# Dequantising all feed-forward weights ahead of the first chunk's scores, in bursts over two pairs of PSUM banks

### Which function is being tuned?

```python
def _dequant(qw, qz, sc, g_idx):
    wq = qw[:, None, :] >> shifts[None, :, None] & NIB          # 8 values in a word, along rows
    zq = (qz[:, :, None] >> shifts[None, None, :] & NIB) + 1.0   # one row for 128 input rows
    return sc[g_idx] * (wq - zq[g_idx])

def _L0_xattn_ref(q, k, v, Wq, bq, Wk, bk, Wv, bv, interference, amp, Wo, bo):
    # heads 16, sub-heads 4, depth 8; each projection is mixed by the interference matrix
    qh, kh, vh = interfere(proj(q, Wq, bq)), interfere(proj(k, Wk, bk)), interfere(proj(v, Wv, bv))
    scores = jnp.einsum('bhqdm,bhkdm->bhqkm', qh, kh) / math.sqrt(dk)
    weights = jax.nn.softmax(scores, axis=3)
    out = jnp.einsum('bhqkm,bhkdm->bhqdm', weights, vh)
    return out.reshape(b, s, dm) @ Wo.T + bo

x = x + _L0_xattn_ref(_layernorm(x), ctx, ctx, ...)
w_gu, w_d = _dequant(gate/up: 512 x 2752), _dequant(down: 1376 x 512)
gate, up = split(_layernorm(x) @ w_gu)
x = x + (silu(gate) * up) @ w_d
```

### What was edited?

- All 35 pieces are dequantised before the first chunk's queries are projected, in five bursts of 6, 6, 8, 10 and 10 ticks that stand after the scales, after the first and second weight's splitting, and after the key and value projections. The slices of the first chunk are left empty.
- Pieces alternate between two pairs of banks, and the stages of a piece are spread over more ticks (product three ticks after the integers instead of one, low half five instead of three).
- The conversion to bfloat16 of the even pieces moves from ScalarE to GpSimd.
- The tables of gate/up scales and zero points are made "wide": loaded over 128 and 32 partitions, split there on VectorE, and then laid out as rows by 16 small transfers. Before, they were made on 96 (or 4) partitions of 2752 values.
- The reordering of Wo moves from VectorE to ScalarE; the one-hot masks move from GpSimd to VectorE, the one for the down weights (96 x 1376) between the second burst and the second weight.
- The loads are put in another order, and the scales of the quantised weights are computed ahead of the others.

```diff
-TICKS = ND + 3
-FIRST_SLOT = 2
-TICK_ENDS = [0] * FIRST_SLOT + [TICKS * (k + 1) // (SLICES - FIRST_SLOT) for k in range(SLICES - FIRST_SLOT)]
-def ticks(slot):
-    return range(TICK_ENDS[slot - 1] if slot else 0, TICK_ENDS[slot])
+TICKS = ND + 5
+PLACES = ["scales", "w0", "w1", "keys", "values"]
+TICKS_AT = {"scales": 6, "w0": 6, "w1": 8, "keys": 10, "values": 10}
...
-            if first:
-                for i in range(2, len(PIECES)):
-                    e.wait_ge(S["d_int"], units_before(i - 1))
-                    load_piece(e, i)
...
+            load_w(e, 1)
+            e.dma_start(scw, sc_gu.rearrange("g (r n) -> (g r) n", r=32)).then_inc(S["scw_loaded"], 16)
+            e.dma_start(zraww[0:32, :], qz_gu.rearrange("g (r n) -> (g r) n", r=8)).then_inc(S["zw_loaded"], 16)
...
+            load_w(e, 2)
+            e.dma_start(gidx_gu[0:96, :].bitcast(I32), gi_gu.partition_broadcast(96)).then_inc(S["gi_loaded"], 16)
+            load_w(e, 0), load_w(e, 3)
+            for c in range(4):
+                load_ctx_max(e, c)
+            e.wait_ge(S["sc_zeroed"], 2)
+            e.wait_ge(S["wide_ready"], 1)
+            for i in range(PARTS):
+                for g in range(GROUPS_GU):
+                    e.dma_start(sc3_gu[32 * i + g:32 * i + g + 1, :], sc3w[32 * g:32 * g + 32, i, :]).then_inc(S["sc_table"], 16)
+            e.wait_ge(S["zwide_ready"], 1)
+            for g in range(GROUPS_GU):
+                e.dma_start(z_gu[g:g + 1, :], zw[8 * g:8 * g + 8, :]).then_inc(S["z_table"], 16)
+            for c in range(4, NCHUNK):
+                load_ctx_max(e, c)
             e.dma_start(cin, c_d[0]).then_inc(S["ctx_loaded"], 16)
             e.dma_start(xin, x_d[0]).then_inc(S["x_loaded"], 16)
             load_piece(e, 0)
             load_piece(e, 1)
...
             e.dma_start(bo_row[:, :], bo.partition_broadcast(P)).then_inc(S["bo_loaded"], 16)
+            for i in range(2, len(PIECES)):
+                load_next_piece(e, i)
...
+        def load_next_piece(e, i):
+            e.wait_ge(S["d_int"], units_before(i - 1))
+            load_piece(e, i)
...
+            e.wait_ge(S["fold_evicted"], 4)
+            for t in range(TILES):
+                pe_transpose_tile(e, -1, f"cT{t}", cin, S["ctx_loaded"], 16)
+            pe_ticks(e, "scales")
+            pe_ticks(e, "w0")
+            pe_ticks(e, "w1")
+        def pe_ticks(e, place):
+            for n in ticks(place):
+                pe_dequant(e, n - 2)
+        def dq_banks(n):
+            return (JB[0], JB[1]) if n % 2 == 0 else (GB, UB)
...
+            reached(e, S["d_w"], n - 1)
+            e.matmul(scale[0:m, 0:cols], hot[0:64 + groups, pick], sc3[0:64 + groups, c0:c0 + cols], start=True, stop=True)
+            e.matmul(diff[0:m, 0:cols], hot[0:groups, pick], z[0:groups, c0:c0 + cols], start=True, stop=False)
+            e.wait_ge(S[f"d_conv{n % 2}"], n // 2 + 1)
+            e.matmul(diff[0:m, 0:cols], ident16[0:m, 0:m], wbf[n % 2][0:m, 0:cols], start=False, stop=True).then_inc(S["d_gathered"], 1)
...
-                e.wait_ge(S["fold_evicted"], 4)
-                for t in range(TILES):
-                    pe_transpose_tile(e, -1, f"cT{t}", cin, S["ctx_loaded"], 16)
                 e.wait_ge(S["wlo_done"], 1)
                 e.wait_ge(S["t_lo"], t_at(-1, "cT1"))
             pe_project(e, 1, 0, AB[0], cxT)
             pe_project(e, 1, 1, AB[1], cxT)
             if first:
+                pe_ticks(e, "keys")
                 e.wait_ge(S["wlo_done"], 2)
                 for t in range(TILES):
                     pe_rows(e, 2, t, AB[2 + t], cxT, S["proj_done"])
+                pe_ticks(e, "values")
+                e.wait_ge(S["qk_evicted"], 2)
                 for i in range(TILES):
                     pe_transpose_tile(e, -1, f"xT{i}", xln, S["xln_ready"], i + 1)
                 e.wait_ge(S["wlo_done"], 3)
                 e.wait_ge(S["t_lo"], t_at(-1, "xT1"))
+                e.wait_ge(S["d_w"], ND)
...
+                if w == 3:
+                    act_permute(e)
...
             act_whi(e, 0)
             act_hi(e, -1, "cT0"), act_hi(e, -1, "cT1")
+            act_ticks(e, "scales")
+            act_ticks(e, "w0")
             act_whi(e, 1)
+            act_ticks(e, "w1")
...
+        def act_permute(e):
+            e.wait_ge(S["w_loaded3"], 16)
+            for g in range(KB):
+                for hh in range(2):
+                    for j in range(2):
+                        for a in range(2):
+                            at = (4 * hh + 2 * j + a) * 64
+                            ins = e.activation(wop[g][:, at:at + 64].rearrange("p (i q d) -> p i q d", i=KB, q=2),
+                                               ap(wraw[3][:, g], 0, P, 64 * hh + 32 * a + j, [(128, KB), (2, 2), (4, 8)]), ACT.Copy)
+            ins.then_inc(S["wo_permuted"], 1)
+        def act_ticks(e, place):
+            for n in ticks(place):
+                if n % 2:
+                    dequant_conv(lambda out, src: e.activation(out, src, ACT.Copy), e, n)
+                act_dequant_scaled(e, n - 2)
+                act_dequant_hi(e, n - 4)
...
-            if first:
-                for n in ticks(k):
-                    act_dequant(e, n)
...
                 act_whi(e, 2)
+                act_ticks(e, "keys")
             else:
                 act_hi(e, c, "x2T0"), act_hi(e, c, "x2T1")
             act_qk(e, c, 1, 1, 1)
             if first:
                 act_whi(e, 3)
-                act_scale_part(e, 1)
                 act_v_hi(e, c)
+                act_ticks(e, "values")
                 e.wait_ge(S["wlo_done"], 3)
                 act_hi(e, -1, "xT0"), act_hi(e, -1, "xT1")
-                act_scale_part(e, 2)
...
+            dve_tables(e)
+            dve_zeros_d(e)
+            for i in range(4):
+                w = WORDER[i]
                 e.wait_ge(S[f"w_loaded{w}"], 16)
-                if i == 3:
-                    for g in range(KB):
-                        for hh in range(2):
-                            for j in range(2):
-                                for a in range(2):
-                                    at = (4 * hh + 2 * j + a) * 64
-                                    ins = e.tensor_copy(wop[g][:, at:at + 64].rearrange("p (i q d) -> p i q d", i=KB, q=2),
-                                                        ap(wraw[3][:, g], 0, P, 64 * hh + 32 * a + j, [(128, KB), (2, 2), (4, 8)]))
-                    ins.then_inc(S["wo_permuted"], 1)
                 e.tensor_reduce(MX[:, w:w + 1], wraw[w], mybir.AxisListType.XY, ALU.max, apply_absolute_value=True).then_inc(S["wmax_done"], 1)
-            e.wait_ge(S["bias_evicted"], 1)
...
-            e.wait_ge(S["sc_loaded"], 32 * PARTS)
-            e.tensor_reduce(MX[0:GROUPS_GU, 8:9], scgu[0:GROUPS_GU, :], AX_X, ALU.max, apply_absolute_value=True)
-            e.tensor_reduce(MX[0:GROUPS_D, 9:10], scd[0:GROUPS_D, :], AX_X, ALU.max, apply_absolute_value=True)
+                if i == 1:
+                    e.wait_ge(S["bias_evicted"], 1)
...
+            dve_hot_gu(e)
...
+            dve_ticks(e, "scales")
             dve_wlo(e, 0)
             dve_lo(e, -1, "cT0"), dve_lo(e, -1, "cT1")
+            dve_ticks(e, "w0")
+            dve_hot_d(e)
             dve_wlo(e, 1)
+            dve_ticks(e, "w1")
...
+        def dve_tables(e):
...
+            e.tensor_copy(ident16[:, :], ident[:, :]).then_inc(S["ident16_ready"], 1)
+            e.wait_ge(S["scw_loaded"], 16)
+            e.tensor_reduce(MXQ[:, 0:1], scw, AX_X, ALU.max, apply_absolute_value=True)
+            link(e, e.tensor_copy(sc3w[:, 0, :], scw))
+            link(e, e.tensor_tensor(restw, scw, sc3w[:, 0, :], ALU.subtract))
+            link(e, e.tensor_copy(sc3w[:, 1, :], restw))
+            e.tensor_tensor(sc3w[:, 2, :], restw, sc3w[:, 1, :], ALU.subtract).then_inc(S["wide_ready"], 1)
+            e.wait_ge(S["zw_loaded"], 16)
+            for k in range(8):
+                ins = e.tensor_scalar(ap(zintw, 0, 32, k, [(8, ZW)]), zraww[0:32, :], 4 * k, 15,
+                                      ALU.logical_shift_right, ALU.bitwise_and)
+            link(e, ins)
+            e.tensor_scalar(zw[0:32, :], zintw[0:32, :], -1.0, -1.0, ALU.mult, ALU.add).then_inc(S["zwide_ready"], 1)
+            e.wait_ge(S["sc_loaded"], 16 * PARTS)
+            e.tensor_reduce(MXQ[0:GROUPS_D, 1:2], scd[0:GROUPS_D, :], AX_X, ALU.max, apply_absolute_value=True).then_inc(S["maxq_ready"], 1)
+        def dve_hot_gu(e):
+            e.wait_ge(S["gi_loaded"], 16)
+            h, g, raw = hot_fg[0:96, :], hot_gg[0:96, :], gidx_gu[0:96, :].bitcast(I32)
+            link(e, e.tensor_copy(h, raw))
+            link(e, e.tensor_scalar(g, h, 0.0, float(GROUPS_GU), ALU.is_lt, ALU.mult))
+            link(e, e.tensor_tensor(h, h, g, ALU.add))
+            link(e, e.tensor_scalar(h, h, 0.0, float(GROUPS_GU - 1), ALU.max, ALU.min))
+            e.tensor_scalar(hot_gu[0:96, :], h, GM[0:96], None, ALU.is_equal).then_inc(S["hot_ready"], 1)
```

(153 more changed lines are left out.)

60 lines of the change are left out of this document (26 added, 34 removed).

### Where does the old version spend its time?

One profiled execution on the slowest core, in us unless ns is written; L12 is line 12 of the kernel. 1 busy time (PEld: TensorE's weight loads), 2 busy tenths in 40 slices (PEclk: granted clock), 3 DMA queues, 4 the chain that ended last, 5 costly groups with the idle time before them and its releaser, 6 DMA issues.

```text
span 904.6 us, 23874 instructions
## 1 busy us (share of the span) xinstructions
PE 772.6 (85%) x9953; PEld 562.3 (62%) x9953; DVE 510.2 (56%) x1013; ACT 438.3 (48%) x806; POOL 326.8 (36%) x290
## 2 busy tenths in 40 slices
PE   5306457766799999999999999999999999999898
PEld 5303323322278857876787778677857885787484
DVE  6987745554465646655574556456645663644421
ACT  1426355676365526662555455454635462655120
POOL 6732324555314530543064114412431352144220
PEclk9758655565599999999999999999999999999999
DMA  8900113222101011002100110011001100010000
GB/s 248 292 23 1 50 32 89 69 56 63 32 25 28 3 49 50 3 3 71 28 2 14 60 28 3 13 60 28 2 21 52 28 2 25 3 27 3 24 1 23
DMA packets 20702, 36.98 MB, mean 41 GB/s; under 512 B 3374, under 2 KB 7602, under 8 KB 20592
## 3 DMA queue, kind: packets, MB, share of 16 engines
q1 hardware_dynamic: 20604, 35.48, 13.5%
HBM read 26.56 MB, written 4.19 MB: 34 GB/s over the span
## 4 chain that ended last, share of the span: by engine, by line
PE 67%; DVE 15%; ACT 8%; issue 6%; DMA 2%; SPq 1%; DVEq 0%; ACTq 0%; POOL 0%
PE bank L511 16%; PE bank L526 13%; PE bank L482 9%; PE bank L492 9%; PE bank L644 4%; DVE nmf L1166 4%; PE bank L638 3%; PE bank L661 3%; ACT arena L849 3%; PE bank L619 2%; PE bank L459 2%; DVE arena L1094 2%; DMA arena<-in_L_xattn_Wo 2%; DVE arena L985 2%; PE bank L443 2%
## 5 line engine op out<-in xcount | busy, mean ns | idle before, releaser
L511 PE MATMUL bank<-arena,WGU 128*128 128x256 f16 (+1 forms) x2112 | 247.0, 274 | 1.4 <-DVE arena L709 1.4
L511 PEld LDWEIGHTS bank<-arena,WGU 128*128 128x128 f16 (+1 forms) x2112 | 206.2, 100 | 27.5 <-DVE arena L709 1.6
L1368 POOL TENSOR_TENSOR arena<-arena 128x512 f16<-128x512 f32 x128 | 147.0, 1173 | 190.5 <-ACT arena L856 190.5
L482 PE MATMUL bank<-arena,WT 128*128 128x256 f16 x768 | 91.3, 281 | 40.4 <-DVE arena L709 39.1
L526 PE MATMUL bank<-WD,arena 128*128 128x512 f16 (+1 forms) x528 | 121.1, 379 | 0.0
L849 ACT ACTIVATE arena<-bank,small 128x512 f32<-128x512 f32 x128 | 89.1, 776 | 58.3 <-PE bank L644 58.3
L1355 POOL TENSOR_TENSOR arena<-arena 128x512 f16<-128x512 f32 (+1 forms) x48 | 51.7, 1077 | 172.2 <-ACT arena L829 172.2
L482 PEld LDWEIGHTS bank<-arena,WT 128*128 128x128 f16 x768 | 76.9, 101 | 54.6 <-issue 43.1
L492 PE MATMUL bank<-WT,arena 128*128 128x512 f16 x384 | 88.0, 387 | 1.8 <-DVE arena L707 1.8
L526 PEld LDWEIGHTS bank<-WD,arena 128*128 128x128 f16 (+1 forms) x528 | 49.4, 98 | 53.2
L1166 DVE TENSOR_REDUCE nmf<-bank 128x8 f32<-128x512 f32 x128 | 79.4, 682 | 4.4 <-PE bank L619 4.2
(11 more groups left out here) (157 smaller groups left out, 1068.8 us busy)
## 6 DMA issues: line engine op xcount, KB each, us to landing
arena<-in_L_ffn_qweight_gu SPq DMA_DIRECT2D x8, 688.0 KB, 5.4
arena<-arena SPq DMA_DIRECT2D x32, 144.0 KB, 3.0
WT<-in_ctx SPq DMA_DIRECT2D x8, 512.0 KB, 15.1
arena<-in_ctx SPq DMA_DIRECT2D x8, 512.0 KB, 3.7
arena<-in_x SPq DMA_DIRECT2D x8, 512.0 KB, 3.6
out_y<-arena SPq DMA_DIRECT2D x16, 256.0 KB, 2.1
arena<-in_L_ffn_qweight_down SPq DMA_DIRECT2D x10, 256.0 KB, 3.4
arena<-in_L_xattn_Wk SPq DMA_DIRECT2D x1, 1024.0 KB, 6.6
```

Source lines behind the costliest of these rows:

```text
L482: mm = e.matmul(jb[:, g2 * TOK:(g2 + 1) * TOK], WT[:, w, sp, kb, g * P:(g + 1) * P], src[:, mp, kb, :], start=(n == 0), stop=(n == 11))
L511: mm = e.matmul(pb[0:m, i * TOK:(i + 1) * TOK], WGU[:, sp, kb, half * INTER + fb * P:half * INTER + fb * P + m], x2T[:, mp, kb, :], start= ...
L1368: e.tensor_tensor(phl[:, a, 1, :], pring[:, a, :], phl[:, a, 0, :], ALU.subtract).then_inc(S["p_lo"], 1)
```

### How long did it take before?

| what | value |
|---|---|
| device time, median of 3 (range) | 905.43 us (904.95 to 906.18) |
| the profiled execution, its own time / span of its trace | 906.32 us / 904.6 us |
| TensorE busy, share of the span | 772.6 us, 85% |
| VectorE / ScalarE / GpSimd busy | 510.2 / 438.3 / 326.8 us |
| mean granted TensorE clock (1.00 is 2.4 GHz) | 0.902 |
| VectorE busy in 60:70, 70:80, 80:90, 90:100, 100:110 us | 8.01, 5.04, 9.11, 9.97, 5.60 us |
| TensorE busy in 240:260 and 260:280 us | 19.71 and 20.00 us |
| row maximum of the scores on VectorE, 128 x 512, mean | 682 ns |
| exponential on ScalarE, 128 x 512, mean | 776 ns |
| maximum of the gate/up scales on VectorE, 4 x 2752 | 2997 ns |
| granted clock in 110:120, 140:150, 170:180, 220:230 us | 0.50 in each |

### What did the forecast say?

The prediction took the chain of 35 pieces, 3.19 us each on one bank pair, to bound the first chunk's attention, and TensorE the later loop. Setup -13, attention -67 and pieces +63 gave -17 us: 888 us, range 870 to 905.

### What happened to the run time?

Run time went down by 2.4%.

The kernel after takes 883.69 us (881.06 to 884.44) against 905.29 us for the kernel before in the same comparison; the ratio is 0.9755, 95% interval 0.9733 to 0.9776.

A forecast was written before the change was run, and what follows sets the result against it.

The forecast's parts named there:

- Total and range: Whole kernel: -13 - 67 + 63 = -17 us, giving 888 us, range 870 to 905; faster 0.86.
- The reordering of Wo leaves VectorE and takes 14.4 us out of the chain: Setup ahead of the scales: 14.38 us of reordering go to ScalarE; projection work starts near 47 instead of 59.95 us, about -13 us.
- The pieces cost 63 us ahead of the scores: From 59.95 us to the first scores: 35 pieces pass first, so the stretch takes about 112 instead of 49 us, +63 us.
- save 67 us in the attention: First chunk's attention, rid of the woven pieces: 64 instead of 131 us, -67 us.
- Two bank pairs put the recurrence: Dequantising pieces: recurrence falls to about 1.6 us a piece, below the engines' own work (VectorE 1.02 and 0.69 us).
- The strongest way to the other side: Bursts: in-order engines and piece loads hold near 3.19 us, 35 pieces add 112 instead of 63 us, about 937 us; slower 0.10.
- The attention alone: First chunk's attention without pieces: four batches 50 us, the tail 14, so 64 us.
- The clock, counted at nothing: First 248 us: the clock stays mostly at its lower level in both kernels, so nothing is counted for it.

### Why the time was forecast rightly, and two of the three reasons wrongly

**The main cause.** The kernel became faster because GpSimd lost its large operations in the setup and the projections, and VectorE no longer stands behind them. With only the one-hot masks moved from GpSimd to VectorE the kernel before fell from 905.7 to 898.3 us, and the 32 copies that reorder Wo from 14.4 to 4.1 us, the longest copy from 4866 to 236 ns. With idle work put on GpSimd where the 2752-wide tables had been subtracted, a kernel with the new setup and the pieces woven in as before rose from 884.2 to 894.5 us, 8.85 us of it between the first weight split and the first scores. That prices the same work in a kernel where it met other operations of VectorE than in the kernel before. These two, 7.4 us and about 9 us, are most of the 21.6 us. The other 5 us or so were not isolated; a reduction of the gate/up scales on four partitions (2.9 us in the old chain) went away with the wide tables, and so did VectorE's work on the old zero-point table, which was not in the chain.

By the Trainium skill, page "SBUF — State Buffer", section "Who interferes with whom", VectorE and GpSimd share one pair of ports as an exclusive lock, held for a whole instruction where VectorE runs copies, casts and scalar operations in two-port modes; VectorE's operations with two inputs in SBUF contend with a GpSimd operation that reads SBUF, while reductions do not contend. The traces agree with it: a copy of 0.2 us took 4866 ns beside a GpSimd operation of 4.86 us, a subtraction with two inputs of 128 x 2048 took 6.65 us instead of 2.35 beside one of 5.38 us, and the row maximum of a weight took 2.27 us beside GpSimd's masks and 2.29 us without them. So the figures fit waiting for a shared port; the runs themselves show only that these operations of VectorE are long beside GpSimd's and short without them.

**Total and range: right, in part by luck.** 888 us with 870 to 905 was forecast, 883.7 measured. Of the forecast gain of 17 us, 13 were to come ahead of the first weight split and 4 from moving the pieces. In the kernel with the new setup and the old weave the split came 13.4 us earlier, the projections behind it were 8.65 us shorter, and moving the pieces then gave about nothing. The 4 us wrongly given to the move stood in for half of a gain that the sum did not have.

**"The reordering of Wo leaves VectorE and takes 14.4 us out of the chain": the number was nearly right, the reason was wrong.** The first weight's split came 11.5 us earlier, 13 were forecast. But with the reordering put back on VectorE the kernel took 883.9 us, the same as without. The step that failed took a duration in the chain as work. Of the 14.4 us only 4 were copying; 32 copies of 0.2 us in the median could have told it ahead. What remained of the reordering hid behind the loads: in the kernel after VectorE waits 3.8 us for x, which lands at 40.6 us. The 16 small transfers of the tables stand in the queue of loads ahead of it, from 14.6 to 26.0 us.

**"The pieces cost 63 us ahead of the scores and save 67 us in the attention": the sizes were right, the baseline was wrong.** 61.7 and 72.9 us were measured. The same setup with the pieces woven into the attention as before took 884.2 us, so moving the pieces gave nothing that can be measured. Against that kernel the bursts cost 70.3 us and save 73.1. The 63 us rested on 49 us of projections without pieces, with VectorE busy for 37 of them; some 10 of those were VectorE standing behind GpSimd's two subtractions (6.65 us where 2.35 were work, 6.8 where 1.4 were), and in the kernel without them the projections take 40.2 us. The net gain of the move was therefore credited with what the tables had given.

**"Two bank pairs put the recurrence (the time from a piece to the next that the reuse of banks allows) at 1.6 us, below the engines' own work of 1.7": half right.** Two pairs are what makes the bursts pay: with one pair the kernel took 932.2 us, 48 us more. But the order is the other way round. Products came 1.8 us apart, about three matmuls of 0.6 us, while VectorE's own two operations took 0.70 and 0.68 us and GpSimd's share about 1.6 us (1.27, and half of 0.67). The 1.02 us that the prediction had for the first of them was a duration with waiting in it once more: 1.39 to 1.47 us where it started together with an operation of GpSimd, 0.48 us otherwise. And without the zero points' matmul the pieces took 0.22 us less each on average, and 0.32 us less within a burst (1.49 us instead of 1.81). TensorE is part of the pace at the lower clock (granted 0.50 in 80:90 and 110:120 us, where it was busy for 8.3 and 8.8 of 10 us).

**"The strongest way to the other side: bursts at today's 3.2 us, 937 us": priced well, not what happened.** With one pair of banks, and so for another reason than loads or the engines' order, products came 2.7 to 3.8 us apart in the bursts, and the kernel took 932 us.

**The attention alone** was forecast at 64 us and took 58.6. Its four batches took 49.3 us, to the end of the last exponential, where 50 were forecast; its tail took 9.3 instead of 14.

**The clock, counted at nothing,** was low in both kernels: granted 0.50 to 0.84 in the stretches of the first chunk's attention before, 0.50 to 0.67 from 160 to 220 us after.

### What carries over to other kernels?

Before a long VectorE stretch in the chain is priced as work, compare its minimum or median with its mean: single instructions far above the others, beside a long GpSimd operation of the same length, are waiting. Moving GpSimd's large elementwise operations to VectorE can make the chain shorter although VectorE gets more to do; here the two masks took GpSimd 26 us, and as some 9 us more work on VectorE they took 7 us off the kernel. A before-and-after table of stages does not tell which part of a change with several parts earned the time; the run that keeps one part and undoes the other does.

### What was not expected of the hardware?

- One VectorE copy of 128 x 64 words, 0.20 us by itself, took 4.87 us beside a GpSimd operation of 4.86 us, and a cast of 86 columns took 4.76 us beside one of 4.98 us.
- With 35 matmuls left out of the first chunk the later loop became 20 us slower: TensorE stood for about 3 us at the start of a turn (16.6 us in total against 1.0), with nothing in the trace to wait for. By the Trainium skill, page "Runtime: NRT & Kernel Launch", section "Instruction fetch mechanics", a taken branch to code outside the small window of fetched instructions waits for its transfer; whether a shift of the loop in that window is the cause here, no run shows. An experiment that removes instructions ahead of a loop has to be read up to the loop, and not by its total alone.
